# Gated cross-attention block with routed experts: row buffers and column words primed ahead of the weights' splitting, the first expert's padding issued by ScalarE

## The edit

The four small memsets that give the first `y_ok` and `meta_ok` stand in front of the four weight splits on VectorE, no longer behind them. The two DMAs that prepare the padding of expert 0 (one row at the end of the room, then the 384 records) leave SyncE's program for ScalarE's: the first ahead of the last copy of a centred row, the second behind the activation that warms Gelu.

```diff
@@ sync
             sp.wait_ge(const_ok, CONSTS)
-            sp.dma_start(rec[NE * ROOM - 1:NE * ROOM, :], pad_rec[0:1, 0, :]).then_inc(pads_in[0], PAD_PRIMED)
             sp.wait_ge(turns_ok, 1)
...
-            sp.wait_ge(pads_in[0], PAD_PRIMED)
-            pad_expert(0)
@@ scalar
             centred(NB + 1, (NB + 1) % CH)
+            act.wait_ge(const_ok, CONSTS)
+            act.dma_start(rec[NE * ROOM - 1:NE * ROOM, :], pad_rec[0:1, 0, :]).then_inc(pads_in[0], PAD_PRIMED)
             centred_copy(LAST)
...
             nc.scalar.activation(warm[:], b_col[:, 0:1], ACT.Gelu).then_inc(gelu_ok, FC)
             done = 0
+            act.wait_ge(pads_in[0], PAD_PRIMED)
             act.wait_ge(turns_ok, 1)
+            at = act.value_load(end_at[0:1, 0:1], min_val=0, max_val=ROWS)
+            act.dma_start(rec[bass.ds(at, TRIO), :].rearrange("(h p) c -> p h c", p=P), pad_rec[:]).then_inc(pads_in[0], 16)
@@ vector
             nc.vector.tensor_scalar(turns[:], turns_i[:], 9, None, ALU.arith_shift_right).then_inc(turns_ok, 1)
+            for part in range(PARTS):
+                nc.vector.memset(warm_y[:, part:part + 1], 0.0).then_inc(y_ok[part], 1)
+            nc.vector.memset(warm_v[:], 0.0).then_inc(meta_ok, 1)
...
             for e in range(AHEAD):
                 split_up(e)
-            for part in range(PARTS):
-                nc.vector.memset(warm_y[:, part:part + 1], 0.0).then_inc(y_ok[part], 1)
-            nc.vector.memset(warm_v[:], 0.0).then_inc(meta_ok, 1)
```

## The program it belongs to

```python
x = x + jnp.tanh(g_xattn[0]) * _L0_xattn_ref(_layernorm(x), ctx_1024, ctx_1024, Wq, bq, Wk, bk, Wv, bv, Wo, bo)
x = x + jnp.tanh(g_ffn[0]) * _L0_ffn_ref(_layernorm(x), router_w, router_b, expert_up, expert_down)

def _L0_ffn_ref(x, router_w, router_b, expert_up, expert_down):
    x_flat = x.reshape(-1, D)
    probs = jax.nn.softmax(x_flat @ router_w + router_b, axis=-1)
    top_w, top_idx = jax.lax.top_k(probs, 2)
    comb = jnp.sum(top_w[..., None] * jax.nn.one_hot(top_idx, E), axis=1)
    for e in range(E):
        h = jax.nn.gelu(x_flat @ expert_up[e].T, approximate=False)
        output = output + comb[:, e:e + 1] * (h @ expert_down[e].T)
```

## Where the time went without the edit

| what | before |
|---|---|
| median of 3 runs, us | 468.97 (468.71 to 469.57) |
| profiled execution, us | 467.67 (span 465.9) |
| PE busy in the span | 416.7 us (89%) |
| DVE / ACT / POOL busy in the span | 330.6 / 308.7 / 260.4 us |
| PE busy, 310 to 316 us | 0.00 us |
| granted TensorE clock, 308 to 310 and 310 to 312 us | 1.00, 0.94 |
| granted TensorE clock, 312 to 316 us | 0.50 |
| granted TensorE clock, 318.5 to 322.5 us | 0.56 |
| granted TensorE clock, 322.5 to 327.6 us | 1.00 |
| PE busy, 340 to 440 us | 100.00 us |

### Its profile

The page is one execution under the profiler, slowest core; times in us unless marked ns, Lnnn a source line. Parts: engine busy times, 40 slices in busy tenths (PEclk is TensorE's granted clock), DMA queues, the critical chain, the costliest instruction groups (busy, mean ns, idle before and its releaser), DMA issues.

```text
span 465.9 us, 14997 instructions
## 1 busy us (share of the span) xinstructions
PE 416.7 (89%) x4886; PEld 327.4 (70%) x4886; DVE 330.6 (71%) x1136; ACT 308.7 (66%) x890; POOL 260.4 (56%) x318
## 2 busy tenths in 40 slices
PE   2988699999999999999999998657999999999940
PEld 2655367676676767676666766556999999999940
DVE  3888547678889888898898997673556565454547
ACT  1677789999998989998989988271433343344310
POOL 5346934434268477485683945773555655555550
PEclk9999799999999999999999999676999999999985
DMA  4338400000000000000000100123433323322299
GB/s 130 118 109 244 164 1 3 2 4 1 3 20 32 0 25 25 13 24 12 18 30 0 37 16 32 56 70 79 116 95 109 93 77 99 104 81 76 75 304 290
DMA packets 43142, 32.46 MB, mean 70 GB/s; under 512 B 4465, under 2 KB 38770, under 8 KB 43106
## 3 DMA queue, kind: packets, MB, share of 16 engines
q1 hardware_dynamic: 34306, 20.20, 15.8%
q0 software_dynamic: 4576, 9.71, 6.0%
q10 hardware_dynamic: 4224, 2.10, 1.5%
HBM read 18.50 MB, written 13.50 MB: 69 GB/s over the span
## 4 chain that ended last, share of the span: by engine, by line
PE 77%; DVE 10%; issue 4%; ACT 4%; DMA 3%; POOL 1%; DVEq 0%; SPq 0%; ACTq 0%; POOLq 0%
PE bank L1062 14%; PE bank L1189 13%; PE bank L1050 12%; PE bank L1040 11%; PE bank L1180 11%; PE bank L1035 4%; PE bank L1165 2%; PE bank L1077 2%; PE bank L1070 1%; ACT probs L544 1%; DMA halves<-probs,ids 1%; DVE rows_sb L657 1%; DMA KT<-halves 1%; DVE x_all L966 1%; PE bank L1079 1%
## 5 line engine op out<-in xcount | busy, mean ns | idle before, releaser
L544 ACT ACTIVATE probs<-bank,nmax 128x128 f32<-128x128 f32 x512 | 144.5, 401 | 17.6 <-DVE nmax L695 17.6
L488 POOL DMA_INDIRECT halves<-probs,ids x75 | 73.1, 975 | 61.5 <-DVE probs L958 42.9
L625 ACT ACTIVATE rows_sb<-bank 128x384 f32<-128x384 f32 x100 | 49.2, 492 | 84.8 <-PE bank L1180 82.3
L695 DVE TENSOR_REDUCE nmax<-bank 128x4 f32<-128x512 f32 x128 | 82.8, 685 | 30.1 <-PE bank L1040 29.4
L423 POOL DMA_INDIRECT records<-record,places x64 | 63.1, 986 | 47.0 <-DVE places L822 31.1
L567 ACT COPY probsT<-bank 128x512 f32<-128x512 f32 x128 | 76.6, 628 | 5.3 <-PE bank L1050 4.1
L1189 PE MATMUL bank<-KT,rows_sb 128*128 128x128 f32 x600 | 71.1, 275 | 0.0
L1050 PE MATMUL bank<-ident,probs 128*128 128x128 f32 x512 | 70.8, 282 | 0.0
L1189 PEld LDWEIGHTS bank<-KT,rows_sb 128*128 128x128 f32 x600 | 69.0, 192 | 0.0
L1050 PEld LDWEIGHTS bank<-ident,probs 128*128 128x128 f32 x512 | 55.6, 142 | 18.2 <-issue 16.8
L1040 PE MATMUL bank<-Kx,Qx 32*128 32x512 f32 x384 | 62.5, 429 | 0.0
(11 more groups left out here) (171 smaller groups left out, 651.5 us busy)
## 6 DMA issues: line engine op xcount, KB each, us to landing
w_raw<-records SPq DMA_DIRECT2D x26, 207.0 KB
x_all<-in_x SPq DMA_DIRECT2D x8, 256.0 KB, 2.9
rows_sb<-in_ctx SPq DMA_DIRECT2D x8, 256.0 KB, 3.2
down_raw<-in_L_ffn_expert_down SPq DMA_DIRECT2D x1, 2048.0 KB, 15.3
QT<-halves SPq DMA_DIRECT2D x8, 256.0 KB, 5.3
KT<-halves SPq DMA_DIRECT2D x8, 256.0 KB, 4.3
out<-x_all ACTq DMA_DIRECT2D x8, 256.0 KB, 4.0
records<-pad_rec SPq DMA_DIRECT2D x8, 207.0 KB, 3.0
```

The costliest lines, as they stand in the source:

```text
L488: nc.gpsimd.indirect_dma_start(halves[:, :], bass.IndirectOffsetOnAxis(ids[:, part:part + 1].bitcast(U32), 0), y[:, part, :], None).then_i ...
L544: e = nc.scalar.activation(probs[:, p, h], bank[g][:, (h - HG * g) * P:(h - HG * g + 1) * P], ACT.Exp, bias=nmax[:, p, h:h + 1])
L625: nc.scalar.activation(hidden[:, c], bank[c][:, 0:TRIO], ACT.Gelu).then_inc(gelu_ok, 1)
L695: nc.vector.tensor_reduce(nmax[:, p, HG * g:HG * g + HG], bank[g][:].rearrange("p (h k) -> p h k", h=HG), AX.X, ALU.max, negate=True).then ...
```

## Measured

Faster: a run takes 0.72% less time than it did.

The changed kernel takes 465.92 us (465.56 to 466.05) against 469.27 us (468.71 to 469.71) for the kernel before: a ratio of 0.9928, 95% interval 0.9911 to 0.9945, or 3.35 us less. The profiled execution took 465.81 us, with a span of 464.0 us.

What follows compares the result with a forecast made beforehand. TensorE was taken to wait for the first block's load, held by a memset behind VectorE's splits. A gain of 4.1 us less about 0.5 gave 3.6 us, or 465.4 us, range 464.3 to 467.0.

Steps and rivals of the forecast that it cites:

- the first product 4.1 us earlier: On TensorE, for the first block: products with the up weights start near 314.5 us instead of 318.59, 4.1 us earlier.
- 0.5 back behind it: Deduction of about 0.5 us from the gain, for a wait at block 2 and ScalarE's early DMA issue.
- With the same 1.1 us of queue work the load starts near 309.5: On SyncE: the memset ends near 308.4 us, and the first block's load follows after 1.1 us of queue work.
- 2.68 of load: First block's load: keeps its earlier length of 2.68 us and lands near 312.2 us.
- the transposes begin as the block lands: On TensorE: the first block lands near 312.2 us; its transposes take 0.89 us and end near 313.1.
- A wait of 0 to 1 us: Block 2 of expert 0 lands at 323.6 us, its transposes wanted at 323.5: a wait of 0 to 1 us.
- 0.1 on the router's chain: On ScalarE: issuing a DMA early may cost 0.1 us on the router's chain.

## Looking back

### Why the prediction was right, and which of its steps were off

The main cause is what the prediction named: the first block's load waited for a memset that stood behind four weight splits on VectorE. With the change the load starts 2.11 us after the number of turns is written, instead of 5.44, and the first product with the up weights 7.68 us after it, instead of 10.54. This lag is 2.86 us shorter, and the median time of the kernel 3.35 us. With the memsets moved alone the lag is 8.80 us and the kernel's time 0.9973 of that before (interval 0.9949 to 0.9997); with the padding moved alone the lag is 10.50 us and the ratio 0.9997 (0.9978 to 1.0016). So by these single profiles 1.74 us belong to the memsets and 1.12 us to the padding, a part to which the prediction's sum gave no term of its own. The padding's part is only there once the memsets are moved, because SyncE is otherwise idle until the memset comes.

The time was well within the range: 465.92 us against 465.4 forecast. That it came so close is partly luck. The forecast put the first product 4.1 us earlier and gave 0.5 back behind it. The runs show 2.86 us on the lag and nothing given back: two terms of the sum were too short, which made the gain too large by 1.1 us, and the deduction that didn't come about made up for part of that.

- "With the same 1.1 us of queue work the load starts near 309.5", 1.4 us after the turns: this step failed. It took 2.11 us. The 1.1 us were the queue's work behind the memset alone; before the change SyncE had read the number of turns long before, while it waited. Once the memset is early, that read (0.47 us, and 0.18 of arithmetic behind it) lies on the chain too. Moving the memsets back behind the first split, some 1.1 us later, shows it: the load started only 0.08 us later. Cost against the forecast: 0.66 us.
- "2.68 of load" for the first block: after the change that load took 3.16 us, 0.48 us more. The forecast saw the padding's move as free, on a queue that is idle then. But ScalarE was copying weights until shortly before; the padding is issued 0.38 us behind the load and shares the DMA engines with it. With the padding held until the block had landed, the load took 2.72 us and the lag fell from 7.68 to 7.22 us, in one execution. It is likely, not settled, that the overlap is all of it, since one load without any overlap took 3.07 us. The Trainium skill says on its page "DMA: Bandwidth & Descriptors", under "Issuing engines are not separate DMA queues", that DMAs started by different engines run on the same 16 DMA engines and interleave, and that issuing from several saves only the sequencer's time. The trace agrees: 362 packets of the padding moved during the load, and the saving was SyncE's time, 1.20 us of it.
- The working also lets the transposes begin as the block lands. In the profile before there are 0.14 us between the two (316.17 to 316.31), and after the change as well (314.54 to 314.68). With the two above this makes up the 1.2 us between 4.1 and 2.86.
- A wait of 0 to 1 us was expected at the third block of the first expert, "Block 2", which may be loaded only when the last chunk's records have landed. It didn't come about. The last landing was forecast well, 12.4 us after the turns. But with the first product later than forecast, SyncE came to the block's load later too: it was issued 13.3 us after the turns, and SyncE didn't wait for the sends. With the padding held back, which made the first product 0.46 us earlier, the load still came 0.5 us after the last landing (320.7 against 320.2 us). Whether the wait would have come at the lag that was forecast, near 6.4 us, no run shows.
- "0.1 on the router's chain" for the DMA that ScalarE issues early: nothing is seen of it. From the start of the activation ahead of that DMA to the start of the copy behind it it is 1.02 us before and 1.03 after, and from there to the written turns 9.67 before and 9.42 after.

Behind the first product, TensorE's work for the experts takes 122.0 us before and after. The 2.86 us of the lag lie within what the interval of the ratio allows, 2.6 to 4.2 us; the other 0.5 us of the 3.35 between the medians are not told from noise.

### What to carry to other kernels

A small write that gives a consumer its first token belongs ahead of any long work on its engine that the consumer doesn't need; look for it where the first pass of a loop waits for a memset. When such a gate is opened, the next one is often the waiting engine's own sequence of register reads, address arithmetic and DMA issues, which was free while it waited: count it from the new release, not from the old one. A helper transfer that is moved to another queue gives back the first queue's time, here 1.20 us, but still runs on the same DMA engines. Where it can be issued after the urgent load, try that: here, in one execution, the load then took 2.72 us instead of 3.16.

### What the runs showed of the hardware that was not expected

SyncE's time between a semaphore and a dynamic DMA is long: 2.11 us with two register reads, a loop's head and an address, and 1.1 us from the end of the memset, with one read, in the three kernels in which SyncE waited for it. A single read of a word in SBUF on SyncE took 0.27 to 0.28 us in the median, the first after the long wait for the turns 0.47 to 0.48 us in all six.

The gap of TensorE ahead of the first block costs more than its length. The windows of the changed kernel (window, length, busy us of PE, PEld, DVE, ACT and POOL with their instructions, granted clock, DMA share, GB/s):

```profile
310.00:312.00 2.00, 0.74 (x7) 0.50 (x5) 1.93 (x5) 1.98 (x5) 1.43 (x2) 1.00 0.21 72
312.00:314.00 2.00, 0.00 (x0) 0.00 (x0) 1.60 (x3) 0.99 (x2) 1.57 (x2) 0.92 0.63 129
314.00:316.00 2.00, 0.87 (x3) 0.50 (x3) 0.42 (x2) 0.00 (x0) 1.52 (x2) 0.50 0.56 189
317.00:320.00 3.00, 3.00 (x10) 3.00 (x10) 0.18 (x1) 0.98 (x2) 2.39 (x3) 0.50 0.53 134
321.00:323.00 2.00, 2.00 (x21) 2.00 (x20) 1.60 (x6) 0.45 (x1) 0.00 (x0) 1.00 0.00 0
```

TensorE stops near 310.7, the granted clock falls from 1.00 (2.4 GHz) to 0.50 (1.2 GHz) before 314, and the first twelve products run at the lower level: 3.97 us instead of the 2.09 of the next twelve. The change shortened the gap (6.7 us before, 3.9 after) but not by enough to keep the clock. In the six kernels the first twelve products took 3.83 to 4.20 us, so in the changed kernel 1.9 us are still there. With the memsets moved alone the clock stayed low longer after the first product (0.51 from 316 to 321 us, with the first product at 316.07): the first up products, the next block's transposes and the first down products took 7.57 us, against 6.98 us in the changed kernel. That is a part of its time that the lag doesn't show: TensorE's work for the experts took 122.6 us there, and 121.9 to 122.0 in the other five.
